# A decayed neighbour sum with residual and layer norm: transfers in pieces of two steps, residuals earlier, another order of column chunks and a shorter root

### Which function is being tuned?

```python
def _L0_gnn_ref(input, adj, weight, bias):           # N, D = 4096, 64
    support = input @ weight
    mask = (adj != 0).astype(support.dtype)
    rank = jnp.cumsum(mask, axis=1)
    deg = rank[:, -1:]
    k = jnp.minimum(deg, 100.0)
    pos = rank - (deg - k)
    w = mask * jnp.where(pos > 0, 0.5 ** (k - pos), 0.0)
    return w @ support + bias

x = _layernorm(x + _L0_gnn_ref(x, adj, weight, bias), axis=-1)   # eps 1e-5, no affine part
```

### Which lines change?

Transfers of the adjacency have two steps each, the last 12 one each (before: 2, 2, then fours, four pairs and eight singles). The order of chunks after the first 16 steps becomes chunk 0 followed by two of the other three in turn. The residuals move from steps 40, 52, 64, 76 to steps 12, 20, 28, 36. The first `weigh` stands ahead of two copies of the support on ScalarE. Chunk 2's copy with bias goes from VectorE to ScalarE. The reciprocal root of chunks 2 and 3 is computed with fewer dependent operations behind ScalarE's root. Two warm-up matmuls are dropped.

```diff
-    for n in range(12):
+    for n in range(4):
         take(0, 1, 2, 3)
-    for n in range(10):
-        take(0, 1, 0, 2, 3)
+    other = 0
     while left[0] >= 0:
-        take(0, 1, 2, 3)
+        take(0, 1 + other % 3, 1 + (other + 1) % 3)
+        other += 2
+    while other % 3:
+        take(1 + other % 3)
+        other += 1
     while left[1] >= 0:
         take(1, 2, 3)
...
-    sizes = [2, 2] + [4] * ((steps - 4 - 20) // 4) + [2] * 4 + [1] * 8
+    sizes = [2] * ((steps - 4 - 12) // 2) + [1] * 12
...
-    WARM = 14
-    SINGLES = STEPS - 8
-    COPY0, TURN0, SQUARE0 = 104, 108, 111
+    WARM = 12
+    SINGLES = STEPS - 12
+    COPY0, TURN0, SQUARE0 = 106, 110, 113
...
-    assert final == [98, 129, 130, 131]
-    RES0, RES_STEP = 40, 12
+    assert final == [100, 129, 130, 131]
+    RES0, RES_STEP = 12, 8
...
-            gp.memset(eps[:], EPS / 4).then_inc(mhalf_done, 1)
+            gp.memset(eps[:], 4 * EPS).then_inc(mhalf_done, 1)
...
             def turn(c):
-                if c == 1:
-                    pe.wait_ge(copied_act, 1)
+                if c in (1, 2):
+                    pe.wait_ge(copied_act, c)
                 else:
-                    pe.wait_ge(copied, (1, 0, 2, 3)[c])
+                    pe.wait_ge(copied, 1 if c == 0 else 2)
...
+            weigh(0)
             support_copy(2, sums[:, 1], 4)
             support_copy(3, sums[:, 0], 5)
...
-            for s in range(STEPS):
+            for s in range(1, STEPS):
                 weigh(s)
...
-            act.wait_ge(multiplied, final[1] + 1)
-            nc.scalar.activation(hT[:, 1], sums[:, 1], ACT.Identity, bias=bias_c[:, 0:1]).then_inc(copied_act, 1)
+            for c in range(1, 3):
+                act.wait_ge(multiplied, final[c] + 1)
+                nc.scalar.activation(hT[:, c], sums[:, c], ACT.Identity, bias=bias_c[:, 0:1]).then_inc(copied_act, 1)
...
-            nc.scalar.activation(root[:], ss[:, 2 * TC:], ACT.Sqrt, scale=0.25 / D, bias=eps[:, 0:1]).then_inc(rooted, 1)
+            nc.scalar.activation(root[:], ss[:, 2 * TC:], ACT.Sqrt, scale=4.0 / D, bias=eps[:, 0:1]).then_inc(rooted, 1)
...
-            copy(2)
             copy(3)
...
-            v.tensor_scalar(var[:, tiles], ss[:, tiles], 1.0 / D, EPS, ALU.mult, ALU.add).then_inc(varied, 1)
+            v.tensor_scalar(var[:, tiles], ss[:, tiles], 4.0 / D, 4 * EPS, ALU.mult, ALU.add).then_inc(stepped, 1)
+            dve.wait_ge(stepped, 1)
+            v.reciprocal(inverse[:], var[:, tiles]).then_inc(stepped, 1)
             dve.wait_ge(rooted, 1)
-            v.reciprocal(inverse[:], root[:]).then_inc(stepped, 1)
-            dve.wait_ge(stepped, 1)
-            dve.wait_ge(varied, 1)
-            v.scalar_tensor_tensor(other[:], var[:, tiles], 0.25, inverse[:], ALU.mult, ALU.mult).then_inc(stepped, 1)
+            v.reciprocal(half[:], root[:]).then_inc(stepped, 1)
             dve.wait_ge(stepped, 2)
-            v.tensor_tensor(std[:], root[:], other[:], ALU.add).then_inc(stepped, 1)
-            dve.wait_ge(stepped, 3)
-            v.reciprocal(rstd[:, tiles], std[:]).then_inc(stepped, 1)
+            v.tensor_tensor(other[:], root[:], inverse[:], ALU.mult).then_inc(stepped, 1)
             dve.wait_ge(stepped, 4)
+            v.tensor_tensor(rstd[:, tiles], other[:], half[:], ALU.add).then_inc(stepped, 1)
+            dve.wait_ge(stepped, 5)
```

More of the change, by code:

```diff
@@ L138, in gnn_decay_resnorm_kernel @@
         other = sb("other", [P, 2 * TC], fp32)
-        std = sb("std", [P, 2 * TC], fp32)
+        half = sb("half", [P, 2 * TC], fp32)
         rstd = sb("rstd", [P, TILES], fp32)
@@ L180, in gnn_decay_resnorm_kernel @@
         summed = sem("summed")
-        varied = sem("varied")
         powered = sem("powered")
```

### Where does the old version spend its time?

How to read it: one execution, slowest core, us unless ns; L and a number is a source line. 1 busy time by engine, 2 the same in 40 slices (tenths; PEclk the granted TensorE clock), 3 DMA queues, 4 the chain that set the end, 5 groups by cost and what they waited for, 6 DMA issues and landing times.

```text
span 181.6 us, 3784 instructions
## 1 busy us (share of the span) xinstructions
PE 166.9 (92%) x1402; PEld 81.9 (45%) x1402; DVE 146.9 (81%) x246; ACT 152.0 (84%) x154; POOL 14.7 (8%) x34
## 2 busy tenths in 40 slices
PE   7979989999999999999999999999899999999920
PEld 2656634444444355344534434444355444555520
DVE  4887889999998887768796785789699979989682
ACT  3279978888988599779969959989799989999852
POOL 6000000000000000000000000000000008930040
PEclk9999999999999999999999999999999999999995
DMA  5999999999999999999999999999999999993105
GB/s 189 428 438 440 415 440 426 413 433 422 437 410 440 426 419 433 429 420 422 437 426 419 437 422 429 422 433 426 424 424 429 406 426 416 404 411 121 58 2 173
DMA packets 7441, 70.04 MB, mean 386 GB/s; under 512 B 768, under 2 KB 1792, under 8 KB 3200
## 3 DMA queue, kind: packets, MB, share of 16 engines
q1 hardware_dynamic: 7152, 69.55, 91.3%
q10 hardware_dynamic: 272, 0.26, 0.4%
HBM read 68.76 MB, written 1.05 MB: 384 GB/s over the span
## 4 chain that ended last, share of the span: by engine, by line
PE 54%; DMA 24%; DVE 11%; ACT 4%; issue 2%; SPq 2%; DVEq 0%
PE sums L308 29%; DMA adj_sb<-in_adj_dram 24%; PE bits L289 21%; DVE marks L427 6%; PE sums L272 4%; ACT weights L371 3%; DVE marks L435 2%; DVE ss L474 1%; SPq L199 1%; DVE rest L448 1%; PE sums L318 1%; DVE hT L469 0%; DVE y L481 0%; ACT sq L385 0%; DVEq L101 0%
## 5 line engine op out<-in xcount | busy, mean ns | idle before, releaser
L371 ACT ACTIVATE weights<-bits,start 128x1024 int16<-128x1024 f32 x128 | 138.9, 1110 | 15.7 <-PE bits L289 14.0
L308 PE MATMUL sums<-weights,parts 128*64 128x512 bf16 x792 | 107.4, 379 | 0.0
L289 PE MATMUL bits<-marks,rule 128*64 128x512 bf16 x528 | 80.2, 382 | 5.7 <-DVE marks L435 4.1
L427 DVE TENSOR_SCALAR marks<-adj_sb 128x2048 bf16<-128x2048 f32 (+1 forms) x68 | 78.1, 1148 | 4.0 <-issue 3.4
L435 DVE TENSOR_SCALAR marks<-weights 1x1024 int16<-1x1024 int16 x128 | 49.8, 417 | 21.6 <-ACT weights L371 14.6
L308 PEld LDWEIGHTS sums<-weights,parts 128*64 128x64 bf16 x792 | 45.7, 110 | 39.8
L289 PEld LDWEIGHTS bits<-marks,rule 128*64 128x64 bf16 x528 | 27.3, 110 | 45.3 <-DVE marks L435 20.8
L247 POOL TENSOR_TENSOR sq<-sq 128x256 f32<-128x256 f32 (+5 forms) x6 | 6.5, 1078 | 146.5 <-ACT sq L385 146.1
L360 ACT ACTIVATE support<-sums,scale 128x512 f32<-128x512 f32 x4 | 2.7, 687 | 6.5 <-PE sums L266 6.5
L272 PE MATMUL sums<-xT_sb,centre 128*64 128x512 f32 x16 | 7.5, 1029 | 0.0
L324 PE MATMUL bits<-warm 128*128 128x512 bf16 x14 | 5.5, 572 | 1.2 <-DVE warm L451 1.2
(11 more groups left out here) (53 smaller groups left out, 27.3 us busy)
## 6 DMA issues: line engine op xcount, KB each, us to landing
adj_sb<-in_adj_dram SPq DMA_DIRECT2D x27, 2048.0 KB, 20.7
adj_sb<-in_adj_dram SPq DMA_DIRECT2D x6, 1024.0 KB, 20.0
adj_sb<-in_adj_dram SPq DMA_DIRECT2D x8, 512.0 KB, 20.2
out_dram<-y SPq DMA_DIRECT2D x3, 256.0 KB, 2.2
xT_sb<-in_xwb_dram SPq DMA_DIRECT2D x1, 571.5 KB, 5.5
xT_sb<-in_xwb_dram SPq DMA_DIRECT2D x1, 526.0 KB, 3.7
last_sb<-in_adj_last_dram SPq DMA_DIRECT2D x1, 512.0 KB, 4.5
out_dram<-y ACTq DMA_DIRECT2D x1, 256.0 KB, 2.8
```

Of the source, the lines that this page charges most:

```text
L289: last = mm(bits[rows, s % 2, lo:lo + H], rule[:, rows], marks[s // 2 % MRING][:, m:m + H], start=True, stop=True)
L308: last = mm(sums[h * D:(h + 1) * D, c], parts[:, k, u, a], w[:, h * H:(h + 1) * H], start=(b == NB - 1 and a == 0), stop=(b == 0 and a == ...
L371: nc.scalar.activation(weights[s % WRING][:, 0:width], bits[:, s % 2, 0:width], ACT.Relu, bias=b0[:, 0:1]).then_inc(weighed, 1)
L427: v.tensor_scalar(marks[s // 2 % MRING][:, lo:lo + size * C], adj_sb[:, slot:slot + size].rearrange("p s e -> p (s e)"), 0.0, None, ALU.no ...
```

### How fast was the old version?

| | |
|---|---|
| time, median of 3 runs | 183.5 us (183.43 to 183.73) |
| the profiled execution's own time, and its span | 183.34 us, 181.6 us |
| TensorE (PE) matmuls | 166.9 us, 92% |
| ScalarE (ACT) | 152.0 us, 84% |
| VectorE (DVE) | 146.9 us, 81% |
| GpSimd (POOL) | 14.7 us, 8% |
| adjacency transfers, share of 16 DMA engines | 91.3% |
| traffic over the span | 386 GB/s |

### Did it help?

Change in run time: +0.33%.

The kernel after takes 184.17 us (183.98 to 185.01, 16 runs) against 183.5 us: 1.0033 times the kernel before, 95% interval 1.0023 to 1.0043. It is slower by 0.67 us; 182.0 us were forecast. The profiled execution took 184.12 us with a span of 182.4 us, 0.8 us more than before. The main cause is the length of the packets in which the adjacency travels.

A forecast was written before the change was run, and what follows sets the result against it. The prediction took TensorE's backlog behind the full DMA queues to set the end of the stream. Its terms summed as 183.5 - 2.6 (backlog) + 1.4 (small pieces) - 0.25 (root) = 182.0 us, range 180.0 to 183.9.

The forecast's parts named there:

- The backlog at the end is worth 3.0 us, of which 2.6 come: End of the adjacency stream: TensorE runs behind the transfers; about 3.0 us are to be had, 2.6 us counted as gain.
- the prediction's own sum: Without a backlog, the last count follows the last landing (about 165.6 us) by mark 0.67 and carry 0.42: some 166.7 us.
- three reasons for the backlog to go: TensorE's backlog: residuals (7.5 us) move to steps 12 to 36, carries reach back at least three steps, pairs release marks sooner.
- Small pieces cost 1.4 us of transfers: Adjacency stream: pairs at 418 GB/s cost 2.4 us more, 1.2 at half that loss; 1.4 us taken, GpSimd perhaps sharing blame.
- The root saves 0.25 us: In the tail, one reciprocal of 0.25 us leaves the chain; the copy by ScalarE lies off it.
- early Relu: Claimed to lie off the tail's chain, like the copy by ScalarE; no time counted for it.
- The way to a slower kernel that the forecast named: Pairs run throughout at 407 GB/s: 6 us of transfer against 2.85 us of gain, ending at 186.6 us; slower given 0.19.

### Why was the prediction wrong?

The main cause of the outcome: pieces of two steps cut the adjacency's rows from 16 KB to 8 KB, two such packets take 11.6 ns more than one of 16 KB, and a stream that keeps all DMA engines busy therefore ends 2.08 us later (last landing 169.29 in place of 167.21 us). Packets split in that way with everything else as before, the number of transfers too, brought the kernel from 183.59 to 185.58 us; with the old pieces put back into the changed kernel it took 183.02 us. An estimate from the packets alone, 3456 x 11.6 ns over 16 engines, is 2.5 us; why the stream lost a little less is not shown.

Point by point:

- "The backlog at the end is worth 3.0 us, of which 2.6 come": this is the step that failed. It took the last landing to be at 165.6 us, from the window in which the traffic falls to 82 GB/s. That figure is a mean over 16 engines. In the kernel before, the engines still moved 41 GB/s from 166 to 167 us, the last packet of the adjacency ended at 166.73 us (the 16 GB/s behind it are one packet of 16 KB on a queue of instructions), and the last tile landed at 167.21 us. By the prediction's own sum, a mark (0.67 us) and a carry (0.42 us) behind that landing end at 168.30 us, so that 1.41 us, not 3.0, were there to be had before the last count at 169.71 us. From the last landing to the start of the last run of products took 170.31 - 167.21 = 3.10 us before and 171.20 - 169.29 = 1.91 us after: 1.19 us came.
- The prediction gave three reasons for the backlog to go: earlier residuals, a new order in place of the five-step one, and pieces of two that release marks sooner. Only the third held. The old order and the late residuals did hold work up in mid-stream, where the marks of the kernel before started up to 2.3 us behind their landings, but from step 104 on its fours are marked 0.08 to 0.09 us behind them. What was left at the end came after that: the last piece of four landed at 147.03 us and its four steps were worked off only at 151.72 us, while the next pair had landed at 149.52 us. With the new order and the early residuals alone the kernel took 183.49 us against 183.62, and the last mark was 0.81 us late; with the pieces alone, and the old order, it was 0.02 us late.
- "Small pieces cost 1.4 us of transfers": right in kind, too small. The full 2.4 us worked out from 418 GB/s was halved on the guess that GpSimd had a share in the slow windows. The stream ran at 420 GB/s in mid-span too, where GpSimd stood still, and the loss was 2.08 us. The steps that change from fours to pairs are 108, not about 104, and the window read for pairs still held most of a piece of four.
- "The root saves 0.25 us": with the shorter root and chunk 2's copy alone the kernel took 183.11 us against 183.62, 0.51 us less, and VectorE reached its first norm 0.42 us sooner after the root's start. From the end of the last products to the root's start it took 3.16 us in both, so the copy gained nothing there, and the root saves more than was forecast.
- The earlier first `weigh` (the "early Relu") was taken to be off the path, and the two warm-up matmuls left out are not in the sum; no run tried them alone.

By the medians, the pieces alone cost 1.12 us (184.71 against 183.59) and the rest alone gained 0.57 us. The two traces split the outcome by the terms of the forecast, where -2.6 + 1.4 - 0.25 = -1.45 us was expected:

```
                                                    before    after    change
last landing of the adjacency                       167.21   169.29     +2.08
from there to the start of the last products          3.10     1.91     -1.19
end of the last products to the last output landing   8.96     8.49     -0.47
from there to the end of the span                     0.39     0.73     +0.34
```

The sum is +0.76 us, the difference of the spans; the medians differ by +0.67 us. The last row stands in no term of the forecast. The two kernels with pieces of two, 70 transfers each, ended 0.73 us after their last output landing, the six others 0.38 to 0.39 us after theirs, one with 68 transfers among them; why is not shown.

The way to a slower kernel that the forecast named, slower packets throughout, is the one it took, at a smaller price than the 6 us named there and with less backlog to gain than it thought.

### What carries over to other kernels?

Where the DMA engines never pause, the length of a packet is paid for in the kernel's time, here 11.6 ns on 616 and 2.1 us in all: keep rows long in the stream. Small pieces have a worth of their own at the end, where they took the lag of the last mark from 0.62 to 0.02 us; whether small pieces in the last part alone would keep that gain without the loss, no run tried. Read the last landing from the last transfer itself, not from the window in which the mean traffic falls. A backlog in mid-stream costs nothing if it drains before the end, as with the new order alone (183.49 against 183.62 us); look at the lag of the last few tiles ahead of moving any work.

### What did the runs show of the hardware?

Transfers to 64 partitions moved half of what transfers to 128 did: with each four issued as two transfers of 64 partitions, packets of 16 KB took 1220 ns in place of 616, the queue moved 213 GB/s at a DMA share of 1.01, and the kernel took 316.02 us. The two halves together took about twice the time of one transfer to all 128, while the pieces of one step, left at 128 partitions in the same kernel, kept their 162.5 ns for a packet of 4 KB. The Trainium skill says so on the page "SBUF — State Buffer", section "Door 1: The DMA port swizzle (why `[64,N]` ≈ `[32,N]`)": partitions 0 to 63 reach half of the ports, as do 64 to 127. The trace agrees, 213 against 426 GB/s.
